# First tile's first norm in two halves, the values' weights on GpSimd, and statistics, bias and warm-up products of the opening in other places

### What is the reference?

```python
n = layernorm(x)
q, k, v = n @ Wq.T + bq, n @ Wk.T + bk, n @ Wv.T
x = x + layernorm(((q @ k.T) * D) @ v)
n = layernorm(x)
h = silu(n @ w1.T * s1) * (n @ w2.T * s2)      # 128 -> 512
h = gelu(h @ h1.T * sh1)                       # 512 -> 512, exact gelu
h = gelu(h @ h2.T * sh2)
x = x + layernorm(h @ w3.T * s3)               # 512 -> 128
```

### Which lines change?

The first tile's norm statistics, variances and inverse roots are done in two halves with semaphores of their own. GpSimd instead of VectorE subtracts the last column from the values' weights and makes `silu_s`, and rounds the feed-forward weights in other places of its list. The product of the values' weights goes from ahead of the first outer products to between the two halves of the retained sums, into the bank `ps_h[0]`, and ScalarE's copy of it to between the two copies of r. The order of outer products and scores among themselves stays. VectorE does one chunk of the third tile's statistics (`x_third`) between the halves of the attention statistics and three behind the variances, and the third tile's bias (`xs_scaled_mean`) behind the state updates of tile (0, 1). The first half of the x2 transposes stands ahead of the branch, and the warm-up products go from 5, 3 and 4 to 3 and 6. Blank lines are left out of the diff.

```diff
...
-        consts_done, aug_done, gs_done = sem("consts_done"), sem("aug_done"), sem("gs_done")
+        consts_done, aug_done, wv_aug_done, gs_done = sem("consts_done"), sem("aug_done"), sem("wv_aug_done"), sem("gs_done")
...
+        stats_half, rstd_half = [sem("ln0_stats_first"), ln_stats[0]], [sem("ln0_rstd_first"), ln_rstd[0]]
...
             for b in range(2):
                 nc.gpsimd.tensor_copy(xs[b][:, :, P - 1:P], table[:, None, C_GS:C_GS + 1].to_broadcast([P, CHUNKS, 1])).then_inc(gs_done, 1)
             pool.wait_ge(consts_done, 1)
-            inverse_root(t0, 0)
+
+            for h in range(2):
+                part = slice(2 * h, 2 * h + 2)
+                pool.wait_ge(stats_half[h], 3)
+                nc.gpsimd.tensor_tensor(norm0[:, 0, part], var_eps[:, 0, part], neg_half[:, part], ALU.pow).then_inc(rstd_half[h], 1)
+            pool.wait_ge(attn_in, 16)
+            nc.gpsimd.tensor_scalar(wv_aug[:], attn_w[:, A_V:A_V + P], attn_w[:, A_V + P - 1:A_V + P],
+                                    None, ALU.subtract).then_inc(wv_aug_done, 1)
             inverse_root(t1, 0)
+            w_rounded(0, (0, 1))
+            pool.wait_ge(half_s1_done, 1)
+            nc.gpsimd.tensor_tensor(silu_s[:], half_s1[:], scales[:, S_2:S_2 + K], ALU.mult).then_inc(silu_s_done, 1)
             wait(pool, xs_done, count(t1))
-            w_rounded(0, (0, 1))
+            w_rounded(1, range(2))
             inverse_root(t0, 1)
             inverse_root((1, 0), 0)
-            w_rounded(1, range(2))
+            w_rounded(1, range(2, 4))
             inverse_root(t0, 2)
             wait(pool, x2_done, count(t0))
-            w_rounded(1, range(2, 4))
             w_rounded(2, range(4))
             w_rounded(3, (0,))
             for m in range(K - 1):
...
             first_xsT(0)
             first_xsT(1)
             first_y(0)
-            act.wait_ge(av_ps, 2)
-            nc.scalar.activation(v[:], ps_z[1][1][:, 0:P], ACT.Copy).then_inc(av_done, 1)
             first_y(1)
             low_summed(0)
             act.wait_ge(scales_in, 16)
             nc.scalar.mul(half_s1[:], scales[:, S_1:S_1 + K], 0.5).then_inc(half_s1_done, 1)
             first_r(0)
+            act.wait_ge(av_ps, 2)
+            nc.scalar.activation(v[:], ps_h[0][:, 0:P], ACT.Copy).then_inc(av_done, 1)
             first_r(1)
             low_summed(1)
             xsT_copied(t1)
...
             nc.vector.memset(state[0][:, 0, :], 0.0).then_inc(consts_done, 1)
             t0, t1 = (0, 0), (0, 1)
-            def half_stats(i, arrived, values, source, halves=(0, 1)):
-
-                for h in halves:
-                    dve.wait_ge(arrived[h], values)
-                    for c in (2 * h, 2 * h + 1):
-                        last = nc.vector.bn_stats(stats[:, i, c, :], source(c))
-                if 1 in halves:
-                    last.then_inc(ln_stats[i], 1)
+            def half_attn_stats(h):
+
+                dve.wait_ge(attn_half[h], 1)
+                for c in (2 * h, 2 * h + 1):
+                    last = nc.vector.bn_stats(stats[:, 1, c, :], attn_bank(t0, c)[:, chunk(c)])
+                if h == 1:
+                    last.then_inc(ln_stats[1], 1)
             def third_stats(chunks):
...
                 if CHUNKS - 1 in chunks:
                     last.then_inc(ln_stats[0], 1)
-            def half_normed(out, source, i, done):
-                for h in range(2):
-                    for c in (2 * h, 2 * h + 1):
-                        last = nc.vector.tensor_scalar(out(c), source(c), mean_var[:, i, c, 0:1],
-                                                       norm0[:, 0, c:c + 1] if i == 0 else rstd[:, i, c:c + 1], sub, mult)
-                    last.then_inc(done[h], 1)
+            def half_normed(h, out, source, i, done):
+                for c in (2 * h, 2 * h + 1):
+                    last = nc.vector.tensor_scalar(out(c), source(c), mean_var[:, i, c, 0:1],
+                                                   norm0[:, 0, c:c + 1] if i == 0 else rstd[:, i, c:c + 1], sub, mult)
+                last.then_inc(done[h], 1)
             def half_masked(h):
                 dve.wait_ge(scores_ps_half[h], 1)
...
                     wait(dve, state_done, c)
                     nc.vector.scalar_tensor_tensor(out, state[0][:, c, :], G128, HALF_OUTER[c // 2][:, chunk(c)], mult, add).then_inc(state_done, 1)
-            half_stats(0, x0_in, 16, lambda c: x_in[0][:, c, :])
+
+            for h in range(2):
+                dve.wait_ge(x0_in[h], 16)
+                for c in (2 * h, 2 * h + 1):
+                    last = nc.vector.bn_stats(stats[:, 0, c, :], x_in[0][:, c, :])
+                last.then_inc(stats_half[h], 1)
+            for h in range(2):
+                dve.wait_ge(stats_half[h], 1)
+                by_itself(dve, dve_turns)
+                for c in (2 * h, 2 * h + 1):
+                    last = nc.vector.bn_aggr(mean_var[:, 0, c, :], stats[:, 0, c, :])
+                last.then_inc(stats_half[h], 1)
             dve.wait_ge(consts_done, 4)
             dve.wait_ge(table_in, 16)
-            variances(t0, 0)
+            for h in range(2):
+                part = slice(2 * h, 2 * h + 2)
+                dve.wait_ge(stats_half[h], 2)
+                nc.vector.tensor_scalar(var_eps[:, 0, part], mean_var[:, 0, part, 1], eps_col[:],
+                                        table[:, C_IGS2:C_IGS2 + 1], add, mult).then_inc(stats_half[h], 1)
             dve.wait_ge(attn_in, 16)
             for w, col, bias in ((wq_aug, A_Q, A_BQ), (wk_aug, A_K, A_BK)):
                 nc.vector.tensor_copy(w[:, P - 1:P], attn_w[:, bias:bias + 1]).then_inc(aug_done, 1)
                 nc.vector.tensor_scalar(w[:, 0:P - 1], attn_w[:, col:col + P - 1], attn_w[:, col + P - 1:col + P],
                                         None, sub).then_inc(aug_done, 1)
-            dve.wait_ge(ln_rstd[0], 1)
-            half_normed(lambda c: xs[0][:, c, 0:P - 1], lambda c: x_in[0][:, c, 0:P - 1], 0, xs_half)
-            nc.vector.tensor_scalar(wv_aug[:], attn_w[:, A_V:A_V + P], attn_w[:, A_V + P - 1:A_V + P],
-                                    None, sub).then_inc(aug_done, 1)
+            for h in range(2):
+                dve.wait_ge(rstd_half[h], 1)
+                half_normed(h, lambda c: xs[0][:, c, 0:P - 1], lambda c: x_in[0][:, c, 0:P - 1], 0, xs_half)
             x_stats(t1)
             first_states((0,))
             dve.wait_ge(tri_in, 16)
...
             half_masked(1)
             first_states((3,))
             xs_normed(t1)
-            third_stats((0, 1))
-            half_stats(1, attn_half, 1, lambda c: attn_bank(t0, c)[:, chunk(c)], (0,))
-            third_stats((2,))
-            half_stats(1, attn_half, 1, lambda c: attn_bank(t0, c)[:, chunk(c)], (1,))
+            half_attn_stats(0)
+            third_stats((0,))
+            half_attn_stats(1)
             variances(t0, 1)
-            dve.wait_ge(half_s1_done, 1)
-            nc.vector.tensor_tensor(silu_s[:], half_s1[:], scales[:, S_2:S_2 + K], mult).then_inc(silu_s_done, 1)
-            third_stats((3,))
+            third_stats((1, 2, 3))
             variances((1, 0), 0)
             residual1(t0)
-            x1_token_stats(t0)
+            x1_stats(t0)
+            state_chain(t1)
             xs_scaled_mean((1, 0))
-            variances(t0, 2)
-            state_chain(t1)
             dve.wait_ge(ln_rstd[2], 1)
-            half_normed(lambda c: x2[:, c, :], lambda c: x1[0][:, c, :], 2, x2_half)
+            for h in range(2):
+                half_normed(h, lambda c: x2[:, c, :], lambda c: x1[0][:, c, :], 2, x2_half)
             scores_masked(t1)
             for h in range(2):
                 dve.wait_ge(x2T_hi_half[h], 1)
...
                 if is_number(tile, 0):
                     wait(pe, w_hi_done[i], times)
+
+            def first_x2_transposed(h):
+                pe.wait_ge(x2_half[h], 1)
+                for c in (2 * h, 2 * h + 1):
+                    last = nc.tensor.transpose(HALF_X2[h][:, chunk(c)], x2[:, c, :], table[:, C_IDENT:C_IDENT + P])
+                last.then_inc(x2T_ps_half[h], 1)
             def ffn_parts(exact):
...
                         last.then_inc(ffn_ps, 1)
                 t0, t1, t2 = (0, 0), (0, 1), (1, 0)
-                keep_warm(ps_att[0], 4)
-                for h in range(2):
-                    pe.wait_ge(x2_half[h], 1)
-                    for c in (2 * h, 2 * h + 1):
-                        last = nc.tensor.transpose(HALF_X2[h][:, chunk(c)], x2[:, c, :], table[:, C_IDENT:C_IDENT + P])
-                    last.then_inc(x2T_ps_half[h], 1)
+                first_x2_transposed(1)
                 xs_transposed(t2)
                 gated_layer(t0, 0)
                 gated_layer(t0, 1, queries_in_bank=False)
...
             pe.wait_ge(av_done, 1)
             first_queries(0)
             first_queries(1)
-            pe.wait_ge(aug_done, 5)
-            pe.wait_ge(tri_in, 16)
```

(12 more changed lines are left out.)

### What did one profiled run look like?

The page is one execution under the profiler, slowest core; times in us unless marked ns, Lnnn a source line. Parts: engine busy times, 40 slices in busy tenths (PEclk is TensorE's granted clock), DMA queues, the critical chain, the costliest instruction groups (busy, mean ns, idle before and its releaser), DMA issues.

```text
span 446.2 us, 8078 instructions
## 1 busy us (share of the span) xinstructions
PE 435.0 (97%) x2274; PEld 363.1 (81%) x2274; DVE 362.2 (81%) x1073; ACT 322.9 (72%) x585; POOL 263.1 (59%) x220
## 2 busy tenths in 40 slices
PE   8999999999999999999999999999999999999993
PEld 7778878888888888888888888888888888888782
DVE  5977877889888989888897988889898887876634
ACT  4765877777777787677778777787777778766862
POOL 2565675467674656767465676646657665444552
PEclk9999999999999999999999999999999999999997
DMA  8200013111131211112121111213111120100011
GB/s 285 106 0 26 1 48 95 48 49 49 47 96 47 94 47 47 47 47 94 47 94 47 47 47 47 94 47 94 47 47 47 47 97 1 48 0 1 1 47 51
DMA packets 25447, 25.38 MB, mean 57 GB/s; under 512 B 3152, under 2 KB 19920, under 8 KB 25168
## 3 DMA queue, kind: packets, MB, share of 16 engines
q1 hardware_dynamic: 24720, 24.63, 16.6%
q10 hardware_dynamic: 704, 0.47, 0.4%
HBM read 16.92 MB, written 4.24 MB: 47 GB/s over the span
## 4 chain that ended last, share of the span: by engine, by line
PE 87%; ACT 4%; DVE 3%; issue 2%; POOL 1%; DMA 1%; POOLq 0%; DVEq 0%; SPq 0%; ACTq 0%
PE ps_h L1169 48%; PE ps_z L1169 18%; PE ps_att L1136 3%; PE ps_z L1105 3%; PE ps_att L1138 3%; PE ps_att L1147 3%; PE ps_att L1125 3%; PE ps_att L1115 2%; PE ps_att L1088 1%; PE ps_z L1088 1%; ACT low_bits L664 1%; DVE gate L826 1%; ACT ha_hi L553 1%; DVE h_a L834 1%; DMA table<-in_table 1%
## 5 line engine op out<-in xcount | busy, mean ns | idle before, releaser
L565 ACT ACTIVATE h_g<-ps_h,scales 128x512 f32<-128x512 f32 x127 | 87.4, 688 | 59.6 <-PE ps_h L1169 59.1
L1169 PE MATMUL ps_h<-ha_hi,w_hi 128*128 128x512 f32 x256 | 102.1, 399 | 0.2
L1169 PE MATMUL ps_h<-hb_hi,w_hi 128*128 128x512 f32 (+1 forms) x256 | 101.6, 397 | 0.0
L1169 PE MATMUL ps_h<-ha_lo,w_hi 128*128 128x512 f32 x256 | 100.3, 392 | 0.8 <-DVE ha_lo L751 0.8
L1169 PE MATMUL ps_h<-hb_lo,w_hi 128*128 128x512 f32 (+1 forms) x256 | 99.4, 389 | 0.0
L376 POOL TENSOR_TENSOR hc_lo<-h_g,hc_hi 128x512 fp32r<-128x512 f32 x47 | 61.3, 1305 | 48.5 <-DVE ha_lo L751 26.2
L376 POOL TENSOR_TENSOR hb_lo<-h_g,hb_hi 128x512 fp32r<-128x512 f32 x48 | 60.9, 1283 | 23.7 <-ACT hb_hi L567 16.0
L370 POOL TENSOR_TENSOR rstd<-var_eps,neg_half 128x4 f32<-128x4 f32 x47 | 47.6, 1012 | 36.8 <-DVE var_eps L748 35.0
L751 DVE TENSOR_TENSOR ha_lo<-h_a,ha_hi 128x512 fp32r<-128x512 f32 x59 | 50.9, 862 | 9.6 <-ACT ha_hi L553 8.9
L1169 PEld LDWEIGHTS ps_h<-ha_lo,w_hi 128*128 128x128 f32 x256 | 48.2, 188 | 11.4 <-DVE ha_lo L751 1.8
L1169 PEld LDWEIGHTS ps_h<-ha_hi,w_hi 128*128 128x128 f32 x256 | 48.1, 188 | 11.4 <-ACT ha_hi L553 0.5
(11 more groups left out here) (182 smaller groups left out, 806.7 us busy)
## 6 DMA issues: line engine op xcount, KB each, us to landing
rows_all<-rows SPq DMA_DIRECT2D x12, 512.0 KB, 3.6
x_late<-x SPq DMA_DIRECT2D x15, 256.0 KB, 2.4
out<-result SPq DMA_DIRECT2D x15, 256.0 KB, 2.6
x_in<-in_x SPq DMA_DIRECT2D x14, 256.0 KB, 2.9
xT<-in_xT SPq DMA_DIRECT2D x12, 256.0 KB, 3.0
w_raw<-in_ffn_w SPq DMA_DIRECT2D x2, 1024.0 KB, 9.9
w_raw<-in_ffn_w SPq DMA_DIRECT2D x1, 512.0 KB, 6.6
x_third<-in_x SPq DMA_DIRECT2D x1, 256.0 KB, 6.9
```

What stands on the lines that cost most here:

```text
L565: nc.scalar.activation(h_g[m][:], ps_h[m % 2][:], ACT.Gelu, scale=s_m).then_inc(done, 1)
L1169: return nc.tensor.matmul(out, w, half if exact else half.bitcast(F32), start=start, stop=stop)
```

### How long did it take before?

| | before |
|---|---|
| median of 3 runs | 448.6 us (448.35 to 449.52) |
| the profiled execution's own time | 448.11 us |
| its span | 446.2 us |
| PE, PEld busy | 435.0 us (97%), 363.1 us (81%) |
| DVE, ACT, POOL busy | 362.2 us (81%), 322.9 us (72%), 263.1 us (59%) |
| mean granted TensorE clock | 0.995 of full speed |
| first gated product starts | 22.72 us from the span's start |

### What happened to the run time?

Change in run time: +0.50%.

The change made the kernel slower: 451.03 us (median of 7 runs, 450.11 to 451.57) against 448.82 us (median of 7 runs of the kernel before), a ratio of 1.0050 with a 95% interval of 1.0041 to 1.0059. That is 2.2 us more.

A forecast was written before the change was run, and what follows sets the result against it. TensorE sets the pace in the loop; the change acts only on the opening 23 us. Front about 0, two thirds of a microsecond lost, about 0.1 given back: net +0.5 us, 449.1 us, range 447.9 to 450.5.

The forecast's parts named there:

- the price of the dropped warm-up products: Ahead of the x2 transposes on TensorE: dropping the warm-up products gives back about 0.1 us.
- the fall of the clock: TensorE stands nearly 2 us, falls to 1.2 GHz, gated products run at half pace: about 451.5 us; slower outcomes 0.19.
- The front gain: First tile's inverse root by halves: both halves gain about 0.45 us, spent again waiting for v's copy; sum about 0.
- The later statistics and bias: Third tile's statistics and bias, done later, pass two thirds of a microsecond to the gated layer.
- The statistics' term: VectorE does three chunks of third-tile statistics after the first attention variances, not one: residual starts some 0.3 us later.
- The bias' path: Third tile's bias after the state updates delays ScalarE's normalisation, so x2T rounding starts near 22.5 us instead of 21.81.

### Why was the prediction wrong?

The forecast was 449.1 us, no difference over 0.3%; measured were 451.03 us, 2.2 us more than before.

**Main cause.** The change leaves TensorE without warm-up products between the flag's sums (the small products that decide the branch) and the first transposes of x2, the second norm's output. It stands 1.92 us there, its granted clock falls from 1.00 to 0.50 soon after it starts again, and what follows, the second x2 transposes, the third tile's transposes and most of the first gated products, runs at half pace: the same eight gated products took 2.77 us instead of 2.08, and from the second x2 transposes to their end it took 4.30 us instead of 3.09. With six warm-up products put back there and nothing else the changed kernel took 449.09 us instead of 451.03, and the clock stayed at 1.00. So 1.7 to 1.9 of the 2.2 us hang on them; the 1.7 comes out when each time is set against its own runs of the kernel before (448.55 and 448.82 us). Taking the warm-up products at the branch out of the kernel before, and nothing else, brought its median from 448.55 to 449.95 us (ratio 1.0018, interval 1.0004 to 1.0032).

**The step that failed: the price of the dropped warm-up products.** In the forecast's sum, taking them away gives back 0.1 us, which holds only if the clock stays up; the runs put it at a loss of 1.7 to 1.9 us. The forecast did name the fall of the clock, as the strongest way to a clearly slower kernel, and priced it at about 451.5 us, 2.9 over the 448.6 of before. That was nearer to the 451.03 measured than the sum was, and the mechanism was right: a stand of nearly 2 us, then eight gated products at a lower clock. But it gave all slower outcomes together a chance of 0.19, and no reason why the clock should hold. The trace of before could give none: it reads 1.00 all through the opening, but with the very products in it that the change takes away, and the longest that TensorE stood between 6 and 23 us was 0.56 us. The Trainium skill, "TensorE: Matmul & The Clock Gate", section "HAM oscillation — how this bites in real kernels", describes a kernel in which TensorE waits for data between groups of products, the clock gate goes back to half and the next group starts at the half clock. The trace agrees: after the stand the clock read 0.50 from 22.5 to 25.5 us while TensorE was fully busy.

**The front gain: right.** The forecast was that halving the first norm's inverse root brings the first products forward by about 0.45 us, and that the second half of the retained sums loses this again as its bank now waits for v's copy. A half root took 0.69 us (assumed 0.6), the first normed chunk came 0.63 us sooner, and the first retained products still 0.64 us sooner. Then TensorE made the values' weight product and stood 0.42 us for the copy of v, and the second retained half started at 11.72 us instead of 11.66. The forecast sum of about zero is what the trace shows. The gain was real, and the change itself spent it by putting v's bank in the way.

**The later statistics and bias: net size near, one path wrong.** The forecast let the residual start 0.3 us later behind the third tile's statistics, and let the third tile's later bias hold back the first rounding of the transposed x2, from 21.81 to 22.5 us. Two thirds of a microsecond were to pass to the gated layer, for a net of +0.5 (two thirds less 0.1 is nearer 0.6). With the clock kept by six warm-up products, the changed kernel stands 0.5 us over the kernel before (449.09 against 448.55 us, an interval that still includes no difference). The statistics' term came out: the residual starts at 16.78 us instead of 16.52, and x2 at 20.79 instead of 20.54. The bias' path did not. It delayed ScalarE's normalisation of the third tile from 19.60 to 20.65 us, and the first rounding to 22.20, but the chain of waits does not go through that rounding: with the clock kept it goes from x2 through the second transposes and the third tile's transposes on TensorE to the gated products. There the forecast lacked a term: from x2 to the second transposes it is 1.36 us where it was 1.17. The flag's branch, which now stands between the two halves of the transposes, is the likely cause; no run put it back alone. So the net came out near partly by luck. With VectorE's old order put back as well the kernel took 449.14 us, no less than 449.09: x2 then came only 0.05 us sooner, as VectorE stood 0.17 us ahead of the attention variances, for a reason that is open.

**Why nothing is given back.** From the end of the first gated products the traces before and after run in parallel: 1.65 us apart at 24.80 and 26.45 us, 1.68 at 43.60 and 45.28, and 1.64 at TensorE's last products (438.31 and 439.95). TensorE is busy 97% of the span, which leaves the loop little slack to take up a late start.

### What carries over to other kernels?

Products that nobody reads can hold TensorE's clock; before one takes them out, look for the longest stand that is left and price the real products behind it at half pace. A trace with the clock at full speed only tells that the kernel as it stood kept it there. And a step that is moved off one wait pays only if the wait behind it doesn't take it: follow the gain row by row until the first bracket that names a new releaser.

### What did the runs show of the hardware?

In three traces TensorE stood between 1.73 and 1.92 us in the opening, and in all three the clock fell only after products had started again, not at the same distance: about 0.6 us after the first transposes in the changed kernel (21.45 to 22.1 us), 1.0 us in the kernel before without warm-up products (22.22 to 23.2), and 2.0 us in the changed kernel with VectorE's order put back (21.94 to 24.0). No restart is needed for it: behind the last products of the kernel before, at 439.1 us, TensorE stands for good, and the clock read 0.94 from 440 to 442 us and 0.50 from then on. Wherever it fell, the price in the opening was nearly the same: from the second x2 transposes to the end of the eight gated products the three traces have 4.30, 4.43 and 4.44 us, where those that kept the clock have 3.07 to 3.09.

That does not account for the spread of the times. In the changed kernel, executions with a mean granted clock of 0.992 or 0.993 took 450.11 to 450.43 us and those at 0.989 or 0.990 took 451.03 to 451.57 us. Only the shortest of the seven was profiled, so what the others lost beyond it is open, and the mean over a run does not tell it: it also takes in the end, where no products run and the clock falls too.

GpSimd's inverse root costs 1.02 us for four columns and 0.69 us for two, so halving the columns saves a third of one instruction and makes the two together 0.36 us longer.

The landing of the first constants is not fixed: GpSimd's first copy from the table started at 4.13 us in one profile and at 5.28 us in another, of kernels whose first loads are the same.
